# Four stages of a graph network re-ordered: hand-over distances, list order, two products moved to ScalarE, compares moved ahead

**Profiler page.** How to read it: one execution, slowest core, us unless ns; L and a number is a source line. 1 busy time by engine, 2 the same in 40 slices (tenths; PEclk the granted TensorE clock), 3 DMA queues, 4 the chain that set the end, 5 groups by cost and what they waited for, 6 DMA issues and landing times. The chain is left out here.

```text
span 6771.4 us, 110366 instructions
## 1 busy us (share of the span) xinstructions
PE 4960.2 (73%) x24544; PEld 4005.1 (59%) x24544; DVE 4892.1 (72%) x16814; ACT 3084.3 (46%) x6545; POOL 3358.9 (50%) x3190
## 2 busy tenths in 40 slices
PE   2977766888888799889777799999969950043443
PEld 2415545676666688787666689898747730043433
DVE  5786654676777578759888788884569974438998
ACT  0006654665555345425444344442635565532555
POOL 0067667773655471046433322223715547753777
PEclk5558878999999799879999899997979975555555
DMA  2005556544433477547666566664746655552554
GB/s 61 1 11 167 160 134 88 138 157 130 131 118 117 120 217 242 175 127 244 190 194 196 186 200 201 201 198 154 195 136 188 185 165 147 146 170 86 184 185 159
DMA packets 695313, 1050.62 MB, mean 155 GB/s; under 512 B 233290, under 2 KB 293148, under 8 KB 694975
## 3 DMA queue, kind: packets, MB, share of 16 engines
q1 hardware_dynamic: 561662, 786.19, 37.9%
q0 software_dynamic: 133312, 261.08, 14.1%
HBM read 627.62 MB, written 420.63 MB: 155 GB/s over the span
## 5 line engine op out<-in xcount | busy, mean ns | idle before, releaser
L967 POOL DMA_INDIRECT rows<-t_p,srcpos x396 | 433.8, 1095 | 491.0 <-POOLq L139 252.4
L1935 PE MATMUL bank<-bytile,hot 128*128 128x8 f32 x1188 | 254.2, 361 | 549.6 <-DVE hot L1992 549.6
L1935 PEld LDWEIGHTS bank<-bytile,hot 128*128 128x128 f32 x1188 | 253.8, 333 | 550.9 <-issue 547.1
L967 POOL DMA_INDIRECT rows<-t_z,srcpos x198 | 222.5, 1124 | 542.8 <-PE pa L2486 442.0
L1919 POOL DMA_INDIRECT got<-t_scores,srcpos x396 | 422.4, 1067 | 124.1 <-issue 124.1
L2852 PE MATMUL pg<-rows,hot 128*128 128x256 f32 x396 | 236.9, 702 | 299.7 <-DVE ag L2900 287.0
L967 POOL DMA_INDIRECT rows<-t_x,srcpos x198 | 198.7, 1003 | 483.1 <-POOLq L139 384.0
L967 POOL DMA_INDIRECT rows<-t_xz,srcpos x198 | 199.1, 1006 | 331.4 <-PE pa L2326 252.2
L672 POOL DMA_INDIRECT nodelo<-t_holes,rankx x198 | 208.4, 1052 | 276.8 <-DMA t_holes<-holesT 216.8
L1010 DVE SCALAR_TENSOR_TENSOR aT<-aT,wside 128x2 f32<-128x2 f32 x1584 | 273.5, 214 | 53.9 <-ACT aT L1755 10.5
L2852 PEld LDWEIGHTS pg<-rows,hot 128*128 128x128 f32 x396 | 103.8, 322 | 305.7 <-issue 251.0
(11 more groups left out here) (575 smaller groups left out, 17347.0 us busy)
## 6 DMA issues: line engine op xcount, KB each, us to landing
t_x<-x SPq DMA_DIRECT2D x198, 256.0 KB, 2.0
t_p<-p SPq DMA_DIRECT2D x198, 256.0 KB, 2.8
phi<-t_p SPq DMA_DIRECT2D x198, 256.0 KB
plo<-t_p SPq DMA_DIRECT2D x198, 256.0 KB
slotb<-t_slotrow SPq DMA_DIRECT2D x66, 576.0 KB, 4.1
t_x<-x1s SPq DMA_DIRECT2D x99, 256.0 KB
t_xz<-x1s SPq DMA_DIRECT2D x99, 256.0 KB
xs<-t_x SPq DMA_DIRECT2D x99, 256.0 KB, 3.2
```

The costliest lines, as they stand in the source:

```text
L967: pool.indirect_dma_start(out[:, j, :], None, table, bass.IndirectOffsetOnAxis(idx[:, m * GT + j:m * GT + j + 1], 0), bounds_check=table.s ...
L1935: last = pe.matmul(b[:, t % 64, :], hot[c % 2][:, j * P:(j + 1) * P], bytile[:, t, :], start=True, stop=True)
```

**Old kernel.**

- time, median of 3 runs: 6763.16 us (6762.33 to 6772.18)
- the profiled execution's own time: 6773.11 us
- span of its trace: 6771.4 us
- TensorE busy: 4960.2 us (73%)
- VectorE busy: 4892.1 us (72%)
- ScalarE busy: 3084.3 us (46%)
- GpSimd (POOL) busy: 3358.9 us (50%)

**Reference program.**

```python
x = _layernorm(x + _L0_gnn_ref(x, edge_index, L0_gnn_W, L0_gnn_b))     # relu([x, mean of neighbours] @ W + b), rows normalised
x = _layernorm(x + _L1_gnn_ref(x, edge_attr_64, W, A, src, dst))       # softmax over the edges of a node
x = _layernorm(x + _L2_gnn_ref(x, edge_index, edge_weight, ...))       # two blocks of the following, then x @ Wp.T + bp
#   h = layer_norm(x) ; h = segment_sum((h @ W.T)[row] * dis[row] * ew * dis[col], col) + b ; x + relu(h)
x = _layernorm(x + _L3_gnn_ref(x, edge_index, ...))                    # two multi-head attention layers with elu
```

**Change tried.**

- HiSage: roots, scaling, coefficients and dot products each come one group (two steps) later against the row statistics; the copies of the variance move from the dot products to the coefficients.
- HiConvolutions: the stores of z and y come three groups later on the queue that they share with the loads; in the two lower convolutions the stores come two groups later.
- Sage stage of the lower rows: the lists of ScalarE and VectorE go from the oldest group to the youngest.
- Edge scores beside HiLastGat: the 22 one-hot compares with their table sums come before the upper rows instead of after them, and the row scatters of POOL follow 36 pairs of score gathers instead of 12.
- First convolution: the scaled identity and the scaled constant move from VectorE to ScalarE; the bias is added by TensorE in a product of three bf16 parts.

```diff
@@ HiSage.sync
-        in_turn(sp, [(12, 1, stores), (13, 1, store_sc)])
+        in_turn(sp, [(14, 1, stores), (15, 1, store_sc)])
@@ HiSage.scalar
-        in_turn(act, [(2, 1, copies), (6, 1, relus), (9, 1, stds), (11, 1, outs)])
+        in_turn(act, [(2, 1, copies), (6, 1, relus), (11, 1, stds), (13, 1, outs)])
@@ HiSage.vector
         def coefs(t):
             s = t.slot(R)
             need(dve, lane.rooted, t)
-            last = yield from coefficients(dve, steps, lane.std[s][:], lane.mv[s], lane.coef[s])
-            last.then_inc(lane.weighed, 1)
-
-        def dots(t):
-            s = t.slot(R)
-            need(dve, self.made, t)
             freed(dve, self.out_sc, t, 16)
             carry_wait(dve, self.passed)
             dve.tensor_copy(g["vhi"][:, t.tiles()], lane.mv[s][:, :, 1])
             dve.tensor_copy(self.sc[s][:, :, 2], lane.mv[s][:, :, 1])
+            last = yield from coefficients(dve, steps, lane.std[s][:], lane.mv[s], lane.coef[s])
+            last.then_inc(lane.weighed, 1)
+
+        def dots(t):
+            s = t.slot(R)
+            need(dve, self.made, t)
             for j in range(GT):
...
-        in_turn(dve, [(8, 1, ys), (10, 1, coefs), (12, 1, dots)], steps, links=(0, 4))
+        in_turn(dve, [(8, 1, ys), (12, 1, coefs), (14, 1, dots)], steps, links=(0, 4))
@@ HiConvolutions.sync
-        in_turn(sp, [(0, 1, loads), (9, 1, store_z), (15, 1, store_y)])
+        in_turn(sp, [(0, 1, loads), (15, 1, store_z), (21, 1, store_y)])
@@ sage_phase
-                in_turn(act, [(2, 0, copies_a), (2, 0, copies), (5, 0, relus), (7, 0, stds), (9, 0, outs)])
+                in_turn(act, [(9, 0, outs), (7, 0, stds), (5, 0, relus), (2, 0, copies_a), (2, 0, copies)])
-                in_turn(dve, [(3, 0, carries), (6, 0, ys), (8, 0, coefs), (10, 0, dots), (0, 0, hots)], steps, links=(5, 0))
+                in_turn(dve, [(10, 0, dots), (8, 0, coefs), (6, 0, ys), (3, 0, carries), (0, 0, hots)], steps, links=(5, 0))
@@ edge_scores, sync (on VectorE hi.vector(dve) moves in the same way, behind the compares)
                 sp.dma_start(bytile[:], table[:, 0:ETILES, :]).then_inc(loaded, 16)
-                if late:
-                    hi.sync(sp)
                 for c in range(NCHUNK):
...
-                if not late:
-                    hi.sync(sp)
+                hi.sync(sp)
@@ edge_scores, gpsimd
-                ahead = 12
+                ahead = 36
@@ first_gcn_phase
-                in_turn(sp, [(0, 0, load_lo), (11, 0, store_lo)])
+                in_turn(sp, [(0, 0, load_lo), (15, 0, store_lo)])
                 def sums(t):
...
+                    need(pe, owned, t)
...
                 def products_a(t):
                     need(pe, carry_done, t)
                     need(pe, biased, t, back=1)
-                    times(pe, po, aT[t.slot(R)], g["w6T"], 0, D).then_inc(product_a, 1)
+                    for j in range(GT):
+                        pe.matmul(po[:, j, :], g["ones3"][:], g["b6"][:], start=True, stop=False)
+                        for c in range(2):
+                            last = pe.matmul(po[:, j, :], aT[t.slot(R)][:, c, j, :], g["w6T"][:, c, :], start=False, stop=(c == 1))
+                    last.then_inc(product_a, 1)
...
+                def owns(t):
+                    s = t.slot(R)
+                    need(act, summed, t, back=R)
+                    for j in range(GT):
+                        last = act.activation(own[s][:, j, :], g["ident"][:], ACT.Copy, scale=g["dis2"][:, t.tile(j)])
+                    last.then_inc(owned, 1)
+
+                def addends(t):
+                    s = t.slot(R)
+                    need(act, biased, t, back=R)
+                    for j in range(GT):
+                        last = act.activation(add[s][:, j, :], g["c6"][:], ACT.Copy, scale=g["share"][:, t.tile(j)])
+                    last.then_inc(shared, 1)
...
-                in_turn(act, [(2, 0, copies_a), (6, 0, relus), (8, 0, stds), (10, 0, outs)])
+                in_turn(act, [(2, 0, copies_a), (6, 0, relus), (8, 0, stds), (10, 0, outs), (0, 0, owns), (3, 0, addends)])
...
                 def hots(t):
...
-                        dve.tensor_scalar(own[s][:, j, :], g["ident"][:], g["dis2"][:, t.tile(j)], None, ALU.mult)
                         last = dve.tensor_scalar(hot[s][:, j, :], g["iota"][:], g["slot"][:, t.tile(j)], g["normk"][:, t.tile(j)],
                                                  ALU.is_equal, ALU.mult)
...
-                def addends(t):
-                    s = t.slot(R)
-                    for j in range(GT):
-                        last = dve.scalar_tensor_tensor(add[s][:, j, :], g["c6"][:], g["share"][:, t.tile(j)], g["b6"][:], ALU.mult, ALU.add)
-                    steps.mark(last)
...
                     need(dve, product_a, t)
+                    need(dve, shared, t)
...
-                in_turn(dve, [(3, 0, carries), (5, 0, biases), (7, 0, ys), (9, 0, coefs), (3, 0, addends), (0, 0, hots)], steps, links=(4, 0))
+                in_turn(dve, [(3, 0, carries), (5, 0, biases), (7, 0, ys), (9, 0, coefs), (0, 0, hots)], steps, links=(3, 0))
@@ second_gcn_phase
-                in_turn(sp, [(0, 0, loads), (15, 0, store_x3), (19, 0, store_p1)])
+                in_turn(sp, [(0, 0, loads), (19, 0, store_x3), (23, 0, store_p1)])
```

More of the change, by code:

```diff
@@ L75, in build @@
                             ("vsrc", [P, D]), ("vdst", [P, D]),
-                            ("c6", [P, D]), ("c7", [P, D]), ("b6", [P, D]), ("b7", [P, D]),
+                            ("c6", [P, D]), ("c7", [P, D]), ("b7", [P, D]),
                             ("bb6", [P, D]), ("bb7", [P, D]), ("gb1", [P, D]), ("gb2", [P, CW]), ("bpw", [P, D]),
@@ L100, in build @@
         g["b2"] = sb("b2", [3, CW], BF16)
+        g["b6"] = sb("b6", [3, D], BF16)
         for name in ("src", "srcpos", "nodelo"):
@@ L177, in weights @@
         prod = ph.sb("prod", [P, 2, 4, D])
-        bias = ph.sb("bias", [1, 2, D])
-        parts = ph.sb("parts", [1, 2, 3, D], BF16)
-        rest = ph.sb("rest", [1, 2, 2, D])
+        bias = ph.sb("bias", [1, 3, D])
+        parts = ph.sb("parts", [1, 3, 3, D], BF16)
+        rest = ph.sb("rest", [1, 3, 2, D])
         pt = [ph.ps(f"pt{k}", [P, 2 * D]) for k in range(4)]
@@ L206, in _ @@
                     load(att[:, k, :], a[name].rearrange("(a h) c -> a (h c)", a=1).to_broadcast([P, D]))
-                for k, name in (("b6", "L2_gnn_b6"), ("b7", "L2_gnn_b7"), ("gb1", "L3_gnn_b1"), ("gb2", "L3_gnn_b2"),
+                for k, name in (("bb6", "L2_gnn_b6"), ("b7", "L2_gnn_b7"), ("gb1", "L3_gnn_b1"), ("gb2", "L3_gnn_b2"),
                                 ("bpw", "L2_gnn_bp")):
                     load(g[k][:, 0:D], a[name].rearrange("(a c) -> a c", a=1).to_broadcast([P, D]))
-                for k, name in enumerate(("L0_gnn_b", "L3_gnn_b2")):
+                for k, name in enumerate(("L0_gnn_b", "L3_gnn_b2", "L2_gnn_b6")):
                     load(bias[:, k, :], a[name].rearrange("(a c) -> a c", a=1))
                 sp.wait_ge(split, 1)
-                for k, name in enumerate(("b0", "b2")):
+                for k, name in enumerate(("b0", "b2", "b6")):
                     for part in range(3):
                         sp.dma_start(g[name][part:part + 1, 0:D], parts[:, k, part, :]).then_inc(moved, 16)
-                sp.wait_ge(moved, 6 * 16)
+                sp.wait_ge(moved, 9 * 16)
             @block.gpsimd
@@ L305, in _ @@
                 link(last)
-                for c, b, both in (("c6", "b6", "bb6"), ("c7", "b7", "bb7")):
+                for c, b, both in (("c6", "bb6", "bb6"), ("c7", "b7", "bb7")):
                     last = dve.tensor_tensor(g[both][:], g[c][:], g[b][:], ALU.add)
@@ L1153, in coefs @@
             need(dve, lane.rooted, t)
+            freed(dve, self.out_sc, t, 16)
+            carry_wait(dve, self.passed)
+            dve.tensor_copy(g["vhi"][:, t.tiles()], lane.mv[s][:, :, 1])
+            dve.tensor_copy(self.sc[s][:, :, 2], lane.mv[s][:, :, 1])
             last = yield from coefficients(dve, steps, lane.std[s][:], lane.mv[s], lane.coef[s])
@@ L1159, in dots @@
             need(dve, self.made, t)
[L1160 to L1163, removed]
             for j in range(GT):
@@ L1985, in _ @@
                 dve.memset(carryrow[:], -BIG)
-                if late:
-                    hi.vector(dve)
                 for c in range(NCHUNK):
@@ L2009, in _ @@
                     link(dve.scalar_tensor_tensor(cols[:, HEADS:, :], cols[:, HEADS:, :], 0.2, cols[:, HEADS:, :], ALU.mult, ALU.max))
-                if not late:
-                    hi.vector(dve)
+                hi.vector(dve)
                 dve.wait_ge(gathered, ETILES * 16)
@@ L2289, in first_gcn_phase @@
             ph.sem(n + "_lo") for n in ("hotted", "summed", "turned_a", "carry_done", "product", "biased", "rectified", "added", "made"))
+        owned, shared = ph.sem("owned"), ph.sem("shared")
```

**Predicted.** Each of four stages was taken as bound by handovers between engines, not one saturated engine. Gains of 125 + 60 + 45 + 10 = 240 us gave 6525 us, range 6430 to 6630 us, with chance 0.92 of faster.

**After the run.** New time over old: 0.9684, so faster.

The kernel takes 6559.09 us (6558.64 to 6561.28, 4 runs) where the kernel before took 6767.67 us (6762.33 to 6781.81, 4 runs): ratio 0.9684, 95% interval 0.9668 to 0.9701, 209 us faster.

What follows compares the result with a forecast made beforehand.

Steps and rivals of the forecast that it cites:

- Renumbering: Renumbering stage (1115 us): VectorE's 156.5 us and TensorE's 143.8 us waits shrink, POOL and TensorE work stays; 125 us gained.
- 300 us of waits: Renumbering stage: VectorE's 156.5 us for ScalarE's scaled rows plus TensorE's 143.8 us for reloaded rows; not all returns.
- Sage stage: Sage stage (671 us): oldest first removes most of VectorE's 96 us wait for ScalarE's outputs; 60 us gained.
- Last scores: Last scores stage: compares from 6019 to 6098 us leave the end, some 40 us return at the start; 45 us gained.
- First convolution: First convolution (540 us): moving about 1.5 us per group frees VectorE, but ScalarE scaling enters the loop; 10 us gained.
- the old 5.4 us: First convolution: predicted loop time with ScalarE's identity scaling between TensorE's sums of one group and the next group's copy.
- Second convolution: Second convolution: its later stores were taken as nothing, neither gain nor loss.
- The forecast way to a slower kernel: ScalarE loop 7 us per group (+155 us), late ReLU (+90 us), renumbering gives only 100 us: about 6910 us; slower 0.05.

**Why the prediction was right, and where one term was wrong.**

The forecast was 6525 us, 240 us below the time before, as a sum of four gains: 125 us in the renumbering stage, 60 in the sage stage, 45 in the last scores and 10 in the first convolution. Measured were 6559.09 us against 6767.67. The main cause of the gain is that waits between engines and queues went: 139 us in the renumbering stage, 79 in the sage stage and 53 in the last scores, 271 us together. That the sum came so close is partly luck: these three gave 41 us more than forecast, and the two convolutions 58 us less.

**Renumbering: right, 139 us for 125.** The forecast held that two waits would go but not return in full: VectorE's for ScalarE's scaled rows in the upper rows' sage layer, and TensorE's for rows reloaded behind stores in their convolutions. With the old step distances between the functions of that sage layer put back the stage was 1059.0 us long (990.9 with the new ones): 68 us. With the convolutions' stores alone back in front of the loads it was 1039.4 us: 48 us. VectorE's wait for scaled rows was 156.5 us again in the first case and TensorE's for reloaded rows 137.6 in the second. 300 us of waits gave 139 us of time, since POOL's gathers and scatters in series (733 us) now end the stage: its last gathers go on until 1453 us, 67 us after the convolutions' last sums, where before the convolutions came last.

**Sage stage: right in the mechanism, 79 us for 60.** The forecast took the cause to be that ScalarE's outputs stood behind a ReLU that waits for TensorE. With ScalarE's list put back to youngest first the stage took 689.1 us, with VectorE's put back 607.8, against 606.7 with both oldest first. The term was 19 us too small: VectorE's wait of 96 us for the outputs was taken to go in most part, and all but 1.2 us of it went. ScalarE's own wait for TensorE fell from 262 to 55 us too, and TensorE is now busy 572 of 607 us.

**Last scores: right, 53 us for 45.** The forecast was that some 79 us of compares leave the end and about 40 us return at the start. What can return was seen with the lead of POOL's gathers back at 12 pairs: POOL stood 83.8 us for the first upper rows and the stage took 662.9 us, almost the 666.8 of before. The lead of 36 pairs kept these 49 us.

**First convolution: wrong in sign, 36 us lost for 10 gained.** The step that failed is the sum for this stage: VectorE is relieved of 1.5 us a group, and what is left is a loop "of about the old 5.4 us" through ScalarE and TensorE. Two things were wrong in it.

- The 5.4 us was the stage's length over its groups. It holds what VectorE stands for at each end of the loop, and that was in effect taken as fixed. This stand went from 3.8 to 7.7 us a pass, 30.9 to 63.6 us over the stage, which is nearly all of the 36 us. With 64 one-element memsets ahead of the loop, and nothing else changed, the stand was gone, the stage took 527.6 us instead of 588.8, and the kernel 6478.9 us. With 256 of them the stage took 588.6 us and the kernel 6559.8. So the stand follows the loop's place in VectorE's instruction stream. The change made this loop shorter (16418 instructions executed on VectorE in all, 16814 before) and so also moved what lies behind; whether the new length or the new place lengthened the stand was not separated.
- The bias product was put at nothing. It gave TensorE 55.8 us more work. Within a pass the groups are 5.0 us apart, 4.9 before, though VectorE has less to do: in 250 us of the kernel shifted by 64, TensorE was busy 226 us and waited for no other engine, so it and not ScalarE sets the pace.

So the work moved to ScalarE is not what cost 36 us, but it shows no gain either. Without the stand the moved version takes 527.6 us. The old version was not run without its stand; its 552.5 us less the 30.9 us of it are 522 us, an estimate from the two traces.

**Second convolution: forecast unchanged, 12 us lost.** The changed store distances are innocent: with them kept and the first convolution put back it took 806.4 us (807.2 before, 819.2 after). The loss hangs on the place of VectorE's instructions here as well, since the 64 memsets took it away too (804.6 us).

The forecast way to a slower kernel, with a longer ScalarE loop and a late ReLU, did not come: in the sage stage TensorE waited for the ReLU, now later in ScalarE's list, once and for 0.8 us.

Partly open is why one position costs 3.8 us, another 7.7 and another nothing. In seven passes the instruction queue moved 36 packets before and after the change, and one with the shift by 64. VectorE stood while one packet came at each loop end before, and while two came after (one more at the last end of each). What in the place and the length of a loop decides how many it stands for is not shown.

**What to carry to other kernels.**

An engine that works a software-pipelined list in order can hold up finished groups behind a young one that waits; oldest first was worth 82 us on ScalarE, where such a wait stood in front, and about nothing on VectorE. Stores should come late enough on a shared queue that they do not wait ahead of a load; look for the function that waits on a slow engine and see what stands behind it. What leaves the end of a stage must not start its beginning late: without the longer lead of the gathers the move was worth 4 of 53 us. When a loop's step is costed as stage length over groups, take the loop's end out first, and after any change of an engine's instruction count compare the idle time at the loop's head and the packets on the instruction queue, in the stages behind it as well.

**What was not expected of the hardware.**

VectorE stood 7.7 us on average at the head of a loop of nine groups with no wait to name, and the stand followed the place of the loop in the instruction stream: 589 us for the stage as changed, 528 us shifted by 64 instructions, 589 us shifted by 256. The stage behind it, with its own loop, went with it: 819, 805 and 820 us. One such stand at every pass of two loops cost 76 us in these stages, 80 us in the whole kernel, more than a third of what the change gained. Another stand in the second convolution, 3.0 us a pass, stayed at every place that was run (24.2 us in all shifted by 64).

The Trainium skill's page "Runtime: NRT & Kernel Launch", section "Instruction fetch mechanics", states that an engine's instructions are refilled in blocks of 256 and that a taken branch to a target outside the fetched window has to wait for the fetch. The traces agree with the second: over seven passes the instruction queue q14 moved 36 packets where VectorE stood, and a single one where it did not. The return of the stand after a shift by 256 (53.1 us of it, 55.1 unshifted) fits the block of 256 but does not single it out.
